# 28 matmuls of a constant block ahead of a transformer kernel's first transposes

**Trace summary.** One profiled execution on the slowest core, in us unless ns is written; L12 is line 12 of the kernel. 1 busy time (PEld: TensorE's weight loads), 2 busy tenths in 40 slices (PEclk: granted clock), 3 DMA queues, 4 the chain that ended last, 5 costly groups with the idle time before them and its releaser, 6 DMA issues.

```text
span 1642.5 us, 28950 instructions
## 1 busy us (share of the span) xinstructions
PE 1546.5 (94%) x10883; PEld 911.7 (56%) x10898; DVE 1240.7 (76%) x3042; ACT 805.7 (49%) x1544; POOL 146.8 (9%) x162
## 2 busy tenths in 40 slices
PE   5789999998999999999999998999999999898988
PEld 2364565555755466554755556545565557555556
DVE  6969768895589867797678965889658995944844
ACT  2334445545364544645455264554536445463655
POOL 1020120001001020000201001010110011000000
PEclk9999999999999999999999999999999999998999
DMA  9230440015400263011700126001540015304000
GB/s 331 87 111 15 168 136 22 17 39 187 124 3 2 79 210 75 4 39 62 244 22 3 54 100 211 2 17 39 185 126 2 17 47 199 80 2 155 2 28 14
DMA packets 50280, 133.88 MB, mean 82 GB/s; under 512 B 6272, under 2 KB 22592, under 8 KB 45536
## 3 DMA queue, kind: packets, MB, share of 16 engines
q1 hardware_dynamic: 50144, 132.03, 24.4%
HBM read 80.86 MB, written 46.04 MB: 77 GB/s over the span
## 4 chain that ended last, share of the span: by engine, by line
PE 79%; DVE 13%; ACT 3%; DMA 2%; issue 2%; POOL 1%; DVEq 0%; SPq 0%; ACTq 0%; POOLq 0%
PE bank L1762 30%; PE bank L1845 8%; PE bank L2030 7%; PE bank L2043 6%; DVE arena_AB L1537 6%; PE bank L1917 4%; PE bank L1952 4%; PE bank L1929 4%; PE bank L1865 3%; PE bank L1783 3%; PE bank L1770 2%; PE bank L1885 2%; PE bank L1933 1%; DMA arena_AB<-band 1%; PE bank L1795 1%
## 5 line engine op out<-in xcount | busy, mean ns | idle before, releaser
L1537 DVE TENSOR_TENSOR arena_AB<-qT,kT 128x2048 f32<-128x2048 f32 (+3 forms) x240 | 398.5, 1716 | 19.9 <-PE bank L1933 11.0
L1586 DVE CUSTOM_DVE_ANT_0 bank<-bank,causal_b 128x512 f32<-128x512 f32 (+3 forms) x512 | 235.7, 522 | 56.8 <-PE bank L1917 55.7
L1318 ACT ACTIVATE arena_AB<-bank 128x512 f32<-128x512 f32 (+1 forms) x352 | 170.9, 576 | 89.5 <-PE bank L1933 88.9
L1845 PE MATMUL bank<-arena_AB,slot_w 128*32 128x512 f32 x1408 | 193.3, 607 | 19.1 <-DVE arena_AB L1537 17.4
L1355 ACT ACTIVATE arena_F<-bank,kept 128x512 f32<-128x512 f32 (+1 forms) x256 | 156.7, 676 | 30.8 <-PE bank L1762 29.9
L1178 POOL TENSOR_TENSOR rstd_F<-var_eps_F,minus_half 128x4 f32<-128x4 f32 (+1 forms) x34 | 47.2, 1388 | 869.7 <-DVE var_eps_F L1463 869.7
L1762 PE MATMUL bank<-cont_hi,by_cont 128*128 128x512 f32 (+2 forms) x289 | 121.4, 424 | 2.2 <-DVE cont_lo L1669 2.2
L1762 PE MATMUL bank<-arena_F,kept 128*128 128x512 f32 (+1 forms) x272 | 121.0, 577 | 1.9 <-DVE arena_F L1688 1.8
L2043 PE MATMUL bank<-kept,arena_F 128*128 128x256 f32 x512 | 120.9, 382 | 0.7 <-ACT arena_F L1372 0.7
L1762 PE MATMUL bank<-xnT,kept 128*128 128x512 f32 x256 | 119.1, 611 | 1.5 <-issue 0.7
L2030 PE MATMUL bank<-arena_F,kept 128*64 128x512 f32 (+1 forms) x512 | 116.2, 587 | 0.1
(11 more groups left out here) (218 smaller groups left out, 2547.2 us busy)
## 6 DMA issues: line engine op xcount, KB each, us to landing
arena_AB<-band SPq DMA_DIRECT2D x32, 1344.0 KB, 7.9
arena_AB<-stacks SPq DMA_DIRECT2D x64, 384.0 KB
stacks<-arena_AB SPq DMA_DIRECT2D x48, 256.0 KB, 2.8
band<-arena_AB SPq DMA_DIRECT2D x32, 328.0 KB, 2.7
stacks<-xnT SPq DMA_DIRECT2D x32, 256.0 KB, 2.8
band<-kT SPq DMA_DIRECT2D x4, 1352.0 KB, 20.6
stacks<-xn SPq DMA_DIRECT2D x16, 256.0 KB, 2.9
kept<-kept_pack SPq DMA_DIRECT2D x1, 2869.0 KB, 18.9
```

Source lines behind the costliest of these rows:

```text
L1318: nc.scalar.activation(p_T[:, n % RS, cols[0]:cols[-1] + 1, 0:w], ps[:, 0:len(cols) * w].rearrange("p (c q) -> p c q", c=len(cols)), ACT.E ...
L1537: ins = nc.vector.tensor_tensor(prod[SET_AT[i]][:, col:col + c, :], qT[:, hf, :].unsqueeze(1).broadcast_to([P, c, T]), k, ALU.mult)
L1586: ins = nc.vector.tensor_tensor_reduce(out=s, in0=s, in1=causal[:, (TT - 1 - i) * P:T], scale=-1.0, scalar=BIG, op0=ALU.add, op1=ALU.min, ...
L1845: ins = nc.tensor.matmul(ps[HS * col:HS * (col + 1), :], slot_w[:, slot(n), :], prod[SET_AT[i]][:, col, :], start=r == 0, stop=False, skip ...
```

**Timings so far.**

| | before |
|---|---|
| median of 3 runs, us | 1647.8 |
| lowest and highest, us | 1645.11, 1649.25 |
| the profiled execution, its own time, us | 1644.75 |
| span of its profile, us | 1642.5 |
| TensorE busy, share of the span | 94% |
| VectorE busy | 76% |
| ScalarE busy | 49% |
| TensorE in the chain that ended last | 79% |
| VectorE in that chain | 13% |
| mean granted TensorE clock | 0.985 |

**Computes.**

```python
idx = jnp.arange(T)[:, None] - deltas[None, :]        # 44 offsets: 0..40, 96, 128, 384
scores = jnp.einsum('bhtd,bhtjd->bhtj', q, k[:, :, idxc] * (1.0 + scale_embed)) * scale
out = jnp.einsum('bhtj,bhtjd->bhtd', softmax(scores + bias), v[:, :, idxc])
...
x = x + _L0_attn_a_ref(_layernorm(x, axis=-1), ...)   # local attention, called A below
x = x + _L0_ffn_ref(_layernorm(x, axis=-1), ...)      # experts, called F
x = x + _L0_attn_b_ref(_layernorm(x, axis=-1), ...)   # causal attention, called B
x = x + _L0_ffn_ref(_layernorm(x, axis=-1), ...)      # experts, called F, at the end G and H
```

**Modification.** TensorE gets 28 matmuls ahead of everything else it does, each of the 128x128 block of ones with the same block read four times over (512 columns, bf16), into PSUM bank 7, after a wait for `setup_dve` to reach 1. Nobody reads what they write. In the model of the times the estimate for one kind of product goes from 0.9 to 0.87 us. The lists with the order of each engine's work are unchanged.

```diff
--- before.py
+++ after.py
@@ -168,7 +168,7 @@
         needs = [("qk", hf, "ACT"), ("qk", KD + hf, "ACT")]
         if USED_BY[q] is not None:
             needs.append(("prod", USED_BY[q], "PE"))
-        p.put(("prod", q), ("DVE", 0.067 * len(runs(q)) + 0.534 * len(of), *needs), ("PE", 0.9 if r < 3 else 1.3 if g == NG - 1 else 1.1))
+        p.put(("prod", q), ("DVE", 0.067 * len(runs(q)) + 0.534 * len(of), *needs), ("PE", 0.87 if r < 3 else 1.3 if g == NG - 1 else 1.1))
         if r == 3:
             p.put(("sT", hf * NG + g), ("ACT", 0.58, ("prod", q, "PE")))
         if q in between:
@@ -591,6 +591,7 @@
 
 
 BANKS = 8
+EARLY = 28
 SETUP_BANKS = (5, 6)
 
 
@@ -1749,6 +1750,11 @@
 
         @block.tensor
         def _(pe):
+            pe.wait_ge(setup_dve, 1)
+            for _ in range(EARLY):
+                nc.tensor.matmul(bank[7][:], ones_b[:], ones_b[:].unsqueeze(1).broadcast_to([P, 4, P]), start=True,
+                                 stop=True)
+
             pe.wait_ge(pack_a_loaded, 16)
             pe.wait_ge(setup_pool, 12)
 
```

**Forecast.** VectorE was taken to bound the first 68 us, its products waiting for TensorE's first two projections. Projections 2.4 us less and transposes some 0.9 start VectorE 3.3 us earlier: 1647.8 less 3.3 is 1644.5 us, range 1639 to 1649.5.

**Outcome.** New time over old: 0.9974, so close to no change.

| | before | after |
|---|---|---|
| median, us (20 runs each) | 1647.14 | 1643.44 |
| lowest and highest, us | 1644.07, 1653.75 | 1638.90, 1650.31 |
| the profiled execution, its own time, us | 1644.75 | 1641.38 |
| span of its profile, us | 1642.5 | 1639.0 |
| TensorE busy, us | 1546.5 | 1552.3 |

The ratio of after to before is estimated at 0.9974, with a 95% interval from 0.9962 to 0.9986. Such a ratio is an estimate from all runs and not the quotient of the two medians, which is 0.9978 here; the same holds for the ratios of the experiments. The medians stand 3.7 us apart, the two spans 3.5 us. TensorE is 5.8 us busier and the kernel is faster all the same: nearly all of the 9.1 us of new work went into time in which TensorE had waited.

The account below looks back on a forecast made before the run.

Parts of the forecast that it names:

- The prediction's sum: VectorE starts 3.3 us earlier, less what the 28 overrun; 1647.8 less 3.3 is 1644.5 us.
- The projections ahead of the first product: Eight passes on TensorE at full speed take 8 x 0.43 = 3.4 us instead of 5.87, 2.4 us less.
- The transposes: Eight on TensorE once xn is ready: about 1.0 us instead of 1.94, of which some 0.9 us comes through.
- The 28 matmuls: From 1.2 us on TensorE, at 0.303 us each: 8.5 us, ending at about 9.8 us, just before xn is ready.
- such an overrun: With the slow clock at first, the 28 matmuls may end half a microsecond or so late.
- The shift handed down unchanged: From 68 us on the chain hands VectorE's earlier start, 3.3 us less any overrun, down unchanged, since all orders are kept.
- a microsecond or two: Later clock dips and the few PSUM banks swapped move the rest by this much in either direction.
- The way to a slower end: 28 slow matmuls, about 12 us, hold transposes until 13.3 us; swapped banks or lower clock add some: 1654 us.
- The estimate 0.87: May swap a few PSUM banks; with later clock dips, moves the rest by a microsecond or two either way.

**Why the prediction was right, and where its terms were off.**

**The main cause.** The kernel became 3.7 us faster (1647.14 to 1643.44 us, ratio 0.9974 with an interval from 0.9962 to 0.9986) because TensorE does its first transposes and projections at full clock instead of half. VectorE's first product, which waits for two projections and opens 49.09 us of VectorE work without a gap, starts at 16.44 us instead of 19.28, and those 2.84 us are handed down to the end, as far as the noise lets one tell. Two experiments show it from both sides, each against runs of the kernel before taken beside it (1645.89 us). With the 28 matmuls and nothing else of the change the kernel took 1641.48 us, a ratio of 0.9969 (0.9951 to 0.9987). With 28 matmuls of one column, after which TensorE waits again, the transposes and projections were as slow as before, the first product started at 19.71 us, and the kernel took 1645.52 us, a ratio of 0.9995 (0.9978 to 1.0012). The clock itself is read from durations that halve, 0.43 to 0.21 us from one early matmul to the next and 0.85 to 0.43 us from one weight load of the projections to the next; the DMA engines were as busy with the transposes at 1.04 us as with those at 1.94 (1.01 and 1.02 from 10 to 12 us).

**The prediction's sum: 3.3 us off 1647.8, so 1644.5.** Its mechanism held, and 1643.44 us was measured. Its terms were off by some tenths of a microsecond each:

- The projections ahead of the first product were to take 3.4 us instead of 5.87, a gain of 2.4. From TensorE's start on them to ScalarE's copy of k the two traces have 5.89 us (12.67 to 18.56) and 3.71 us (12.01 to 15.72), a gain of 2.18. The 3.4 us were eight spacings of 0.43, while the 5.87 beside them also held the end of the last pass, about 0.3 us, which is there after the change as well.
- The transposes were to bring 0.9 us. From their start to that of the projections it is 2.66 us before (10.01 to 12.67) and 1.87 after (10.14 to 12.01), a gain of 0.79, 0.1 us less.
- The 28 matmuls were to take 8.5 us, taken from the mean of 303 ns of a similar group, or half a microsecond more. They took 9.09 us, since half of them ran at the lower level, 0.43 us each. The transposes started 0.13 us later than before although xn was begun 0.19 us earlier (8.18 against 8.37), so the overrun cost 0.32 us against a TensorE that stood ready. The sum of 3.3 us left such an overrun out, though the text beside it had named it. That 303 ns came near was partly luck: it happens to lie close to the mean of 14 matmuls at either rate (9.09 us by 28, 325 ns), and in another execution only 9 of the 28 ran at the lower level and all took 8.12 us.
- Together, 2.18 + 0.79 - 0.13 = 2.84 us, the shift of the first product in this pair of traces.

The Trainium skill, "TensorE: Matmul & The Clock Gate", in the section "Wait — 56ns, not 53.3ns?", gives 426.7 ns from start to start for 512 columns on the slow array and 215.7 ns on the fast one; the trace agrees, with weight loads 0.43 us apart up to 6.74 us and 13 of them within 2.69 us after that.

**The shift handed down unchanged.** Half right. With 75 early matmuls instead of 28 the first product came 6.40 us late and the kernel ended 7.6 us late, at a ratio of 1.0041 (1.0025 to 1.0058), so the later work has no slack that would swallow most of a shift; the interval, 4.1 to 9.5 us, leaves open whether it takes up a part. "Unchanged" overstates it also within the traces. The lead of after over before was 2.84 us at 70 us, 2.19 at 1005, 4.83 at 1202 and 3.49 near the end. At the step from 2.36 to 4.83 the kernel before had met the lower clock with 16 transposes (3.32 us instead of 1.97), in a window with a mean granted clock of 0.57 where the trace of after has 1.00. The prediction allowed a microsecond or two for this. It can be more: the trace of the kernel with only the new estimate falls from 0.42 us behind that of before at 70 us to 4.16 us near the end, with no early matmul in either. So the 3.49 us at the end of this pair prove nothing by themselves.

**The way to a slower end.** The 28 matmuls were to run at the slow clock all along, take 12 us, and eat up the gain. In none of three traces did they: the clock rose during them each time, and 28 took 9.09 and 8.12 us, 75 took 18.34. What the early matmuls risk was shown by the 75: past the moment at which xn is ready, each costs its own 0.21 us (64 weight loads within 13.70 us).

**The estimate 0.87.** In the model that gives out the PSUM banks, 0.87 us in place of 0.9 was priced at next to nothing, a few banks that swap. Alone it gave a ratio of 1.0002 (0.9986 to 1.0018), and all it does to the plan is to exchange banks 5 and 7 from the seventh call of the experts on. The 28 matmuls with the old estimate had the gain.

**What stays open.** The intervals don't fix the gain beyond some 2.3 to 6.3 us. Three traces without wide early matmuls have the first product at 19.28, 19.64 and 19.71 us and two with 28 of them at 16.44 and 16.34, which is 3.15 us between the means (19.54 and 16.39) and well inside that. That the medians moved by 3.7 us and the sum said 3.3 is thus closer than the noise can test, and whether anything beyond the shift helps at all can't be told from these runs. Nor was a smaller number of wide matmuls run, or one followed by a long wait, so the least that would do isn't known.

**What to carry to other kernels.**

Where TensorE idles at the start for a load and its first products open a long chain on another engine, work that nobody needs can bring the clock up ahead of time, at no cost as long as it ends by the time the input is ready (here a wait of 0.68 us behind it did no harm). Size it by both rates, here 0.43 us each for 9 to 14 matmuls and then 0.21, and not by one mean. Its worth is bounded by the slow stretch ahead of the chain: some 3 us here, 0.2% of a kernel of 1,640 us, less than what single executions differ by (1644.07 to 1653.75 before), so many runs are needed to see it at the end, or the first microseconds of a trace.

**What the runs showed of the hardware that was not expected.**

**The granted clock reads 1.00 in the first microseconds while TensorE works at half speed.** TensorE's windows of the kernel before (us, PE busy, granted clock, DMA share, GB/s):

```profile
14.00:16.00 2.00, 2.00 (x3) 1.00 0.94 402
16.00:18.00 2.00, 2.00 (x5) 1.00 0.96 413
...
30.00:32.00 2.00, 1.48 (x8) 0.68 1.07 281
32.00:34.00 2.00, 1.69 (x12) 0.50 1.10 277
```

From 14 to 16 us the projections' weight loads come 0.85 us apart, the pace of the lower level (1.2 GHz), and the column says 1.00. From 32 to 34 us, where eight matmuls take 1.78 us instead of 1.06, it says 0.50. So at the start of this kernel only the durations tell the clock, and the mean granted clock of a profile (0.985 before, 0.986 after) doesn't contain what this change is about.

**The moment at which the clock rises differs between executions of the same work.** The same 28 matmuls from 1.22 us on took 9.09 us in one profile and 8.12 us in another; with 75 of them the loads come at the narrow spacing from 5.36 us on, with the 28 of the change only from 7.12. Without them, the spacing of the weight loads drops to 0.43 us from 17.07 us in one trace, and from 18.30 us in that of the kernel with the estimate alone. The Trainium skill, "TensorE: Matmul & The Clock Gate", in the section "What's actually happening", says that the number of slow matmuls differs from run to run, and gives 6, 11 and 14 for one kernel; the traces here agree, with about 14 in the profile of after (counted by the weight loads ahead of the narrow spacing, until 7.12 us), 9 where the 28 took 8.12 us, and 10 with the 75.

**The kernel loses the clock again by itself.** At 30 us, in a stretch where TensorE works in bursts of 1.06 us with pauses of 1.1 us between, eight matmuls took 1.80 us in the trace of before and 1.94 us after, at 27.69 us. VectorE sets the pace there. Its 30 products follow one another without a gap in both and take 49.09 us, so these dips don't hold it up.
